# A transformer layer on eight cores: quantized rows transposed by DMA instead of by TensorE

## The edit

The rows lose the 1536 before they are transposed: a second VectorE instruction writes them as bf16 over the fp16 buffer. The queue of SyncE then issues a transposing DMA from SBUF to SBUF, one of 128 x 1024 for q1f and four of 128 x 1024 for q2f. The transposes of TensorE, their slots in Plan and the copies from PSUM are gone. Waits of the buffers go to the DMA's semaphores; quarters 2 and 3 of a tile are quantized two steps after quarters 0 and 1; the first projection of a block begins at the earliest 3 steps after its norm (2 before), the next tile's first projection 10 steps after the Gelu (8 before, then the transposes).

```diff
-        self.not_before(self.ln[fb] + 2)
+        self.not_before(self.ln[fb] + 3)
...
-            self.new_slot("t1", t, 0, 8, TR_COST)
...
-            self.not_before(g + 8)
-            for k in range(4):
-                self.new_slot("t2", t, k, 8, TR_COST)
+            self.not_before(g + 10)
...
+        q1b = q1s.ap().bitcast(BF16)
+        q2b = [x.ap().bitcast(BF16) for x in q2s]
...
+            def flip1(t):
+                e.wait_ge(SM["vQ1"], t + 1)
+                if t:
+                    e.wait_ge(SM["pX"], SLOT[("f1", t - 1, 7)] + 1)
+                e.dma_start_transpose(q1f[:], q1b
+                                      ).then_inc(SM["dT1"], 16)
+
+            def flip2(t, q):
+                e.wait_ge(SM["vQ2"], 4 * t + q + 1)
+                if t and q == 0:
+                    e.wait_ge(SM["pX"], SLOT[("f2", t - 1, 1)] + 1)
+                e.dma_start_transpose(q2f[:, 8 * q:8 * q + 8, :], q2b[q % 2]
+                                      ).then_inc(DT2[q % 2], 16)
...
+            for p in range(NBLK * NKT // 2):
+                qb, ls = divmod(p, STEPS)
+                b, s = divmod(p, NKT // 2)
+                if s == 0 and 1 <= b < NBLK - 1:
+                    load_kvq(b + 1)
+                    if (b + 1) % NP == 0:
+                        load_wo((b + 1) // NP - 1)
+                if qb == 0:
+                    continue
+                fb = qb - 1
+                if ls == PLAN.ln[fb]:
+                    flip1(4 * fb)
+                for t in range(4 * fb, 4 * fb + 4):
+                    if ls == PLAN.gelu[t] and t % 4 < 3:
+                        flip1(t + 1)
+                    if ls == PLAN.rms[t]:
+                        flip2(t, 0)
+                        flip2(t, 1)
+                    if ls == PLAN.rms[t] + 2:
+                        flip2(t, 2)
+                        flip2(t, 3)
             load_wo(NQB - 1)
+            for t in TAIL:
+                flip1(t)
+                for q in range(4):
+                    flip2(t, q)
...
-                        k = SLOT[("t1", t, 0)]
-                        e.wait_ge(SM["vQ1"], t + 1)
-                        wait_slot(k)
-                        for c in range(NDC):
-                            mm = e.transpose(
-                                xbank(k).bitcast(F16)[:, c * 128:(c + 1) * 128],
-                                q1s[:, c * 128:(c + 1) * 128], eye_h[:])
...
+                        e.wait_ge(SM["dT1"], 16 * (t + 1))
...
                 if hf == 0:
-                    e.wait_ge(*DONE[SLOT[("t2", t, 3)]])
+                    e.wait_ge(DT2[0], 32 * (t + 1))
+                    e.wait_ge(DT2[1], 32 * (t + 1))
...
             def quant1(t):
                 w = t % 4
                 e.drain()
+                if t:
+                    e.wait_ge(SM["dT1"], 16 * t)
                 e.tensor_scalar(q1s[:], y1[t % NY][:], s1c[:, w:w + 1],
-                                k1c[:, w:w + 1], ALU.mult, ALU.add
+                                k1c[:, w:w + 1], ALU.mult, ALU.add)
+                e.drain()
+                e.tensor_scalar(q1b, q1s[:], RND, None, ALU.subtract
                                 ).then_inc(SM["vQ1"], 1)
...
             def quant2(t, q):
                 e.drain()
+                if t or q >= 2:
+                    e.wait_ge(DT2[q % 2], 32 * t + 16 * (q // 2))
                 e.tensor_scalar(q2s[q % 2][:], h[:, q * 1024:(q + 1) * 1024],
-                                s2c[:, 0:1], RND, ALU.mult, ALU.add
-                                ).then_inc(SM["vQ2"], 1)
+                                s2c[:, 0:1], RND, ALU.mult, ALU.add)
+                e.drain()
+                e.tensor_scalar(q2b[q % 2], q2s[q % 2][:], RND, None,
+                                ALU.subtract).then_inc(SM["vQ2"], 1)
...
+                    if ls == PLAN.rms[t] + 2:
+                        quant2(t, 2)
+                        quant2(t, 3)
...
                 if kind == "f2" and i == 1 and t < NTT - 1:
                     quant_rows(t + 1)
+                    quant2(t + 1, 2)
+                    quant2(t + 1, 3)
```

More of the change, by code:

```diff
@@ L36 @@
 RATE = 5.2
-TR_COST = 0.6
 WO_STEP = 5
@@ L144, in build_nc @@
             "dB", "dWs0", "dWs1", "dWs2", "dWs3", "vWq", "vW2s", "pW2s",
-            "dWO", "dXr0", "dXr1", "dXr2", "dXr3", "dXr4", "dXr5",
-            "pX", "vX", "aX", "aSQ", "vLN", "aLN", "vQ1", "gB2", "aGE", "vSS", "aRR",
+            "dWO", "dT1", "dT2a", "dT2b", "dXr0", "dXr1", "dXr2", "dXr3", "dXr4", "dXr5",
+            "pX", "vX", "aSQ", "vLN", "aLN", "vQ1", "gB2", "aGE", "vSS", "aRR",
             "vQ2", "vOUT", "dY0", "dY1", "dY2", "dY3", "dY4", "dY5",
@@ L671, in build_nc @@
         TAIL = range(NTT - 4, NTT)
[L672 to L679, removed]
+        DT2 = [SM["dT2a"], SM["dT2b"]]
         def xbank(k):
@@ L817, in wait_slot @@
                 if 2 <= k < K0 + 2:
-                    e.wait_ge(*DONE[k - 2])
+                    e.wait_ge(SM["vX"], k - 1)
                 if k >= K0 + 8:
-                    e.wait_ge(*DONE[k - 8])
+                    e.wait_ge(SM["vX"], k - 7)
             def side():
@@ L872, in side @@
                             yield from ffn2(t - 1, 1)
[L873 to L885, removed]
                 for hf in range(2):
@@ L955, in gelu @@
                 for hf in range(2):
-                    e.wait_ge(*DONE[SLOT[("f1", t, 4 * hf + 3)]])
+                    e.wait_ge(SM["vX"], SLOT[("f1", t, 4 * hf + 3)] + 1)
                     e.activation(h[:, hf * 2048:(hf + 1) * 2048],
@@ L995, in _ @@
                 rms_chain(t)
[L996 to L1003, removed]
         @block.vector
@@ L1108, in h_stats @@
                     hq = h[:, hf * 2048 + q * 1024:hf * 2048 + (q + 1) * 1024]
+                    if t and hf == 0:
+                        e.wait_ge(DT2[q], 32 * t)
                     e.scalar_tensor_tensor(q2s[q][:], hq, 1.0, hq, ALU.mult,
@@ L1156, in evac @@
                             e.drain().then_inc(SM["vLN"], 1)
[L1157 to L1162, removed]
                 elif kind == "f1":
@@ L1171, in evac @@
                         quant1(t + 1)
[L1172 to L1181, removed]
                 else:
```

## What the kernel has to compute

```python
def act_quant(x):
    scale = 127.0 / jnp.clip(jnp.max(jnp.abs(x), axis=-1, keepdims=True), 1e-05)
    q = jnp.clip(jnp.round(x * scale), -128.0, 127.0) / scale
    return x + jax.lax.stop_gradient(q - x)

def bitlinear(x, w, b):
    xq = act_quant(rmsnorm(x))
    wq = weight_quant(w)
    return jnp.einsum('bsd,fd->bsf', xq, wq) + b
h = bitlinear(x, w1, b1)                     # D = 1024 -> F = 4096
h = jax.nn.gelu(h, approximate=False)
return bitlinear(h, w2, b2)                  # F -> D

x = x + _L0_attn_ref(_layernorm(x, axis=-1), Wq, Wk, Wv, Wo)     # x: 4 x 4096 x 1024
x = x + _L0_ffn_ref(_layernorm(x, axis=-1), w1, b1, w2, b2)
```

## The kernel as it stood

| what | value |
|---|---|
| time, median of 3 runs (lowest to highest) | 2017.32 us (2016.34 to 2023.71) |
| the profiled execution: its time / span of its slowest core | 2029.04 / 2027.5 us |
| spans of the eight cores | 1999.0 to 2027.5 us |
| TensorE matmul busy | 1702.7 us, 84% |
| ScalarE busy | 1356.3 us, 67% |
| VectorE busy | 1012.5 us, 50% |
| Exp of attention, L984 | 1024 times 1136 ns |
| attention with feed-forward work beside it | about 720 to 1806 us |
| one step there with first-projection matmuls, by the chain | 2.70 us |
| the fourth block's output projection and feed-forward part | about 1810 to 2027 us |

### One profiled run, no edit

One profiled execution on the slowest core, in us unless ns is written; L12 is line 12 of the kernel. 1 busy time (PEld: TensorE's weight loads), 2 busy tenths in 40 slices (PEclk: granted clock), 3 DMA queues, 4 the chain that ended last, 5 costly groups with the idle time before them and its releaser, 6 DMA issues.

```text
span 2027.5 us, 32923 instructions; the slowest of 8 cores (1999.0 to 2027.5 us)
## 1 busy us (share of the span) xinstructions
PE 1702.7 (84%) x10298; PEld 702.2 (35%) x10298; DVE 1012.5 (50%) x1334; ACT 1356.3 (67%) x1484; POOL 220.9 (11%) x186
## 2 busy tenths in 40 slices
PE   4668789658888998999999898999998989977787
PEld 1224333223333333333333333333333333333443
DVE  6245433157999545435435535435544345266542
ACT  2334354759999878787787876778877767752432
POOL 2223351111112000000000000000000000000100
PEclk9789877779999999999999998999998999989888
DMA  9667665787788421122141111123322111030000
GB/s 209 188 175 213 217 200 173 250 268 253 248 266 264 164 76 56 55 66 66 55 149 55 66 56 65 56 66 103 134 77 66 55 65 46 21 94 0 21 11 21
DMA packets 70062, 237.70 MB, mean 117 GB/s; under 512 B 6480, under 2 KB 33232, under 8 KB 59216
## 3 DMA queue, kind: packets, MB, share of 16 engines
q1 hardware_dynamic: 47792, 162.09, 24.7%
q0 software_dynamic: 22112, 73.51, 12.7%
HBM read 208.40 MB, written 35.65 MB: 120 GB/s over the span
## 4 chain that ended last, share of the span: by engine, by line
PE 50%; ACT 14%; DVE 9%; SPq 9%; DMA 7%; issue 6%; DVEq 4%; POOL 1%; ACTq 1%; POOLq 0%
PE PS L861 11%; ACT Et L984 10%; PE PS L779 8%; PE PS L808 8%; PE PS L797 7%; PE PS L895 7%; SPq L275 6%; PE PS L551 2%; PE PS L832 2%; DMA h<-w2T 2%; DMA b2b<-b2r 2%; ACT h L957 1%; DMA wq_b<-wqE 1%; DVE hm L1113 1%; DVE q2s L1109 1%
## 5 line engine op out<-in xcount | busy, mean ns | idle before, releaser
L984 ACT ACTIVATE Et<-PS,negG 128x1024 bf16<-128x1024 f32 x1024 | 1067.8, 1136 | 285.2 <-PE PS L782 195.3
L779 PE MATMUL PS<-Qp,Kp 64*128 64x512 bf16 x1024 | 393.3, 387 | 92.9 <-ACT Et L984 63.2
L782 PE MATMUL PS<-Qp,Kp 64*128 64x512 bf16 x1024 | 398.9, 393 | 0.0
L797 PE MATMUL PS<-Et,Vp 64*128 64x512 bf16 x1024 | 318.4, 392 | 61.8 <-DVEq L1014 49.7
L800 PE MATMUL PS<-Et,Vp 64*128 64x512 bf16 x1024 | 321.3, 397 | 0.0
L811 PE MATMUL PS<-Et,Vp 64*128 64x512 bf16 x1024 | 314.8, 394 | 0.0
L808 PE MATMUL PS<-Et,Vp 64*128 64x512 bf16 x1024 | 310.3, 388 | 0.3
L861 PE MATMUL PS<-w1q,q1f 128*128 128x512 fp8e4 x1024 | 255.8, 388 | 21.3 <-DVE q1f L1159 21.3
L1165 DVE SCALAR_TENSOR_TENSOR h<-PS,c1o,b1b 128x512 f32<-128x512 f32 x128 | 96.0, 750 | 322.9 <-PE PS L861 321.7
L895 PE MATMUL PS<-w2q,q2f 128*128 128x512 fp8e4 x1024 | 242.5, 384 | 1.6 <-ACT q2f L999 1.6
L779 PEld LDWEIGHTS PS<-Qp,Kp 64*128 64x128 bf16 x1024 | 95.9, 94 | 380.2 <-issue 346.2
(11 more groups left out here) (132 smaller groups left out, 1871.0 us busy)
## 6 DMA issues: line engine op xcount, KB each, us to landing
Vp<-vscr SPq DMA_DIRECT2D x32, 1536.0 KB, 8.4
Kp<-kscr SPq DMA_DIRECT2D x32, 1024.0 KB, 5.9
h<-w2T POOLq DMA_DIRECT2D x64, 512.0 KB, 5.6
xs<-x_tm SPq DMA_DIRECT2D x32, 512.0 KB, 11.4
w1a<-w1T SPq DMA_DIRECT2D x16, 1024.0 KB, 14.9
h<-w1T POOLq DMA_DIRECT2D x32, 512.0 KB, 5.6
vscr<-vst SPq DMA_DIRECT2D x64, 192.0 KB, 3.5
kscr<-kcs SPq DMA_DIRECT2D x64, 128.0 KB
```

Of the source, the lines that this page charges most:

```text
L779: e.matmul(Sp[it % 2][:, 0:512], K[0:64, j * 128:(j + 1) * 128], Q[0:64, :], start=True, stop=True, tile_position=(0, 0), skip_group_check ...
L782: e.matmul(Sp[it % 2][:, 512:1024], K[64:128, j * 128:(j + 1) * 128], Q[64:128, :], start=True, stop=True, tile_position=(64, 0), skip_gro ...
L797: e.matmul(cA, vA(b % 2, j, slice(0, 64)), E[0:64, 0:512], start=(j == 0), stop=False, tile_position=(0, 0), skip_group_check=True)
L984: e.activation(Et[it % NE][:], Sp[it % 2], AF.Exp, bias=negG[:, m:m + 1], scale=SCALE).then_inc(SM["aEX"], 1)
```

## On the chip

The kernel now needs 0.62% less time.

The changed kernel takes 0.9938 of the time of the kernel before, with a 95% interval of 0.9912 to 0.9965: about 12.5 us of 2019 us are saved.

What follows compares the result with a forecast made beforehand. TensorE was taken to set the middle's pace, with Exp on ScalarE bounding steps without feed-forward matmuls. 2017 - 40 + 8 + 29 = 2014 us, lowered to 2010 us as freed waits may be worth more; range 1975 to 2085 us.

Steps and rivals of the forecast that it cites:

- The middle: 40 us: Beside the attention, 720 to 1806 us: freed attention steps and most of TensorE's transpose waits save about 40 us.
- freed ones fall back to the pace of the Exp: Middle: freed steps do not vanish; 4.7 steps of each of twelve tiles gain about 0.4 us each.
- A step without feed-forward work: Middle: bound by two Exp of 1.14 us on ScalarE, 2.27 us, against 2.70 us with feed-forward matmuls.
- The waits freed: Middle: most of TensorE's 17.1 and 5.9 us of waits for transpose evacuations and inputs disappear.
- The 8 us for VectorE: Middle: in-order VectorE waits for a DMA before refilling each buffer; stalls cost 8 us.
- The tail: 29 us: Last four tiles, behind the attention: nothing hides the DMA latency; gaps and first tile lose about 29 us.
- 7 us + 2 T: Tail, second projection's eviction to next first projection: 11.4 us becomes 7 us plus two landings, each taken as 5 us.
- three gaps: Tail, ahead of the next tiles' first projections: 6 us more for each gap.
- the last gap: Tail, before the last projection: 8 us more.
- the first tile: Start of the tail's transposes, at its first tile: 3 us more.
- The other side: Transposing DMA needs 10 us or more, tail loses 75 us, VectorE's waits eat the middle's gain: about 2080 us; slower 0.38.
- queued behind the fourth: Tail: next tile's own transpose waits in the queue behind the fourth quarter's, counted as a landing time in the gap.

## Afterwards

### Why the prediction was right, term by term

**The main cause.** The change saved 12.5 us, 0.9938 of the time before (0.9912 to 0.9965), because two stages moved against each other. Beside the attention, TensorE was rid of 40 transposes a tile and the stage became 38.6 us shorter (1156.5 to 1117.9 us); behind the attention the DMA transposes, in the order in which SyncE's list has them, put their landing times into a chain that nothing hides, and the tail became 26.9 us longer (193.6 to 220.5 us). With TensorE put back for the transposes of the last four tiles alone the kernel took 0.9806 of the time before, the stage beside the attention was 1117.5 us and the tail 190.3 us: the two effects are separate, and the loss is wholly that of the DMA transposes in the tail.

**The forecast of 2010 us, a little faster, with a gain in the stage beside the attention (the middle) and a loss behind it (the tail), was right** in direction and in both stages. That the two sums came so near, 32 us forecast and 38.6 us measured in the middle, 29 and 26.9 us in the tail, is in part luck: inside each, terms were off that cancelled. The chances, 0.44 for faster and 0.18 for the same, leaned further than the forecast itself, which lay 0.4% under 2017 us; the kernel saved 0.6%.

**The middle: 40 us, less 8 us for new waits of VectorE; measured 39 us.** The step was that the attention's steps stay, and that freed ones fall back to the pace of the Exp. It held: with 40 idle transposes a tile put back on TensorE, of which nobody used the result, 28 us came back. Inside the term sizes were off. A step without feed-forward work takes 2.0 us and not 2.27 us, which was twice the mean length of an Exp, 1136 ns: one Exp starts before the one ahead has ended, and in an uncrowded stretch they follow at 1.0 us. So a freed step is worth up to 0.7 us, where 0.4 us was reckoned. Counted in the plans that the two programs build, 330 and 279 steps have feed-forward work beside the attention, so 51 steps are freed, where 12 times 4.7, or 56, were reckoned; 51 times 0.7 us is 36 us, an estimate, and the 28 us that came back are 0.55 us for each. The waits freed are worth less than the rest of the 40 us, which was some 17 us: about 10 us of the 39, by difference, which no run isolates. The 8 us for VectorE did not appear: it waited 40 us for DMAs in the middle, but TensorE's wait for it at the attention's banks fell, from 28.2 to 21.9 us.

**The tail: 29 us; measured 27 us, by terms that were off both ways.** The gap between a tile's second projection and the next first projection was put at 7 us + 2 T, with T the landing time of a transpose, taken as 5 us: 17 us. It was 16.8 us, with T = 3.1 to 3.3 us and 10.4 us besides; the two errors cancelled by chance. The 10.4 us are 5.9 from the eviction to the first issue, 2.8 for VectorE's third and fourth quarters after the first landing, 1.4 until the queue has issued the fourth transpose and can issue the next tile's, and 0.3 about the landings; 7 us did not hold them all. So three gaps cost 5.3 us more each, where 6 was said; the last gap, 8.7 us before and 12.9 us after, 4.2 us (8 said) and the first tile, counted from the last weight load, 1.3 us (3 said). These are 21.5 us. The prediction had no term for the rest: TensorE idles longer, and its matmuls behind the gap are slower. The 256 first-projection matmuls of the tail took 65.3 us, 60.7 before, the second-projection ones 72.4, 71.4 before. The answer by stretches shows it for the changed kernel, a gap and the first projection behind it (stretch, its us, TensorE busy, granted clock, DMA share and GB/s):

```profile
1868.50:1885.25 16.75, 0.00 (x0) 0.56 0.48 110
1885.29:1902.00 16.71, 16.71 (x65) 0.83 0.01 1
1902.00:1915.90 13.90, 13.88 (x65) 1.00 0.00 0
```

64 matmuls of the same shape take 16.7 us at a granted clock of 0.83 (first projection) and 13.9 us at 1.00, the 2.4 GHz level (second projection). In the kernel before, where TensorE did its transposes in the gap, the clock of the gap was 0.70 and that of the first projection behind it 0.89:

```profile
1954.57:1965.90 11.33, 4.58 (x40) 0.70 0.11 46
1965.98:1981.60 15.62, 15.62 (x65) 0.89 0.01 2
```

**The other side, a landing time of 10 us with a kernel of 2080 us, did not come:** the transposes landed in 3.1 to 3.3 us by the median. (Its own sum was loose: a tail 75 us longer and no gain in the middle are 2092 us.) The Trainium skill, "VectorE: DVE Perf Modes", section "The three transpose paths", puts the DMA transpose of a 128x128 block at 1309 ns. Eight such blocks one after the other would take 10.5 us, an estimate from that figure; here the eight blocks of one 128x1024 tile land together in 3.1 to 3.3 us, so they do not queue at that price each.

**What the prediction saw and did not use.** It named the next tile's transpose "queued behind the fourth" and took it for a landing time. It was more: that transpose and the first projection behind it need nothing of the quantization they stood behind. Issued ahead of the four, with all else as in the changed kernel, the tail took 169.6 us and the kernel 0.9689 of the time before. The loss of the tail thus hangs on the order: a serial chain of quantization and transposes is there with either order (from eviction to second projection 15.5 us, 1855.80 to 1871.29 us, in that run), but with 14 us of matmuls beside it only 1.8 to 2.7 us of TensorE's time are lost to it. The kernel before has the same order on TensorE, and turning it there was not run, so nothing here says which kind of transpose is better once the order is right. The Trainium skill, "DMA: Bandwidth & Descriptors", section "Rules for kernel authors", advises to issue a DMA early and to wait for it late, so that its fixed cost is overlapped; this run agrees, with 51 us between the two orders.

### What to carry to other kernels

Weigh a move from one engine to another stage by stage: the same move to DMA transposes was worth 39 us where TensorE set the pace and other work hid the latency, and cost 27 us where a chain of single steps did. When a step becomes a DMA in a serial stage, look at what stands behind it in the queue's list: work that does not depend on it should be issued first. And check a chain estimate by counting the steps between two landings, each with its issue time, not only the landings.

### What the runs showed of the hardware

A transposing DMA of 128x1024 two-byte elements from SBUF to SBUF landed 3.1 to 3.3 us after its issue, and the issue held SyncE's queue for 1.2 us, by the medians, where a plain load held it for 0.32 us. This is the timeline of SyncE in the changed kernel, an ordinary issue and a transposing one (start us, us, count):

```profile
781.54 0.32 SPq L691 DMA_DIRECT2D Vp<-vscr  x1
814.56 1.23 SPq L708 DMA_TRANSPOSE q1f<-q1s  x1
```

Both can be much longer: of the 64 transposes of q2f one held the queue for 10.1 us and one took 16.6 us to land. That was at 990 us, right behind loads of keys, queries, values and output weights on the same queue; in the stretch from 985 to 1010 us the DMA share was 0.98, and 0.32 from 900 to 920 us, where the transposes landed in 3.1 us by the median. That the loads are the cause is not shown by a run of its own.

```profile
L715 SPq DMA_TRANSPOSE q2f<-q2s x64: 1217/1227/10123, 768.1 to 1971.5; - x64
...
DMA to landing us min/median/max: 3.1/3.3/16.6
```

The packets of the profile rose from 70,062 to 154,538 and the bytes from 237.70 to 258.61 MB: (154,538 - 70,062) / 80 is 1,056 packets for a transpose of 256 KB, about 250 bytes each. The loads of keys and values were not slower for it: by the median they landed in 4.8 and 7.0 us, 5.9 and 8.4 us before.

The granted clock behind a gap was not the same in all runs: with TensorE transposing in a gap of 11.4 us, it was 0.89 in the first projection behind it in the kernel before, and 1.00 in the kernel that has TensorE back in the tail alone, with 0.70 in the gap itself both times. It is no matter of one core: the first projections of the tail took 60.6 to 61.3 us on the eight cores of the kernel before, and 57.8 us on seven of the other's (59.3 us on the eighth). What makes that difference, worth 3 us here, stays open.
